# Loading x in chunks on the weights' queue, later column sums, and a block mask read from PSUM

**Profiler page.** The page is one execution under the profiler, slowest core; times in us unless marked ns, Lnnn a source line. Parts: engine busy times, 40 slices in busy tenths (PEclk is TensorE's granted clock), DMA queues, the critical chain, the costliest instruction groups (busy, mean ns, idle before and its releaser), DMA issues.

```text
span 1104.2 us, 11872 instructions; the slowest of 8 cores (1098.2 to 1104.2 us)
## 1 busy us (share of the span) xinstructions
PE 940.1 (85%) x4639; PEld 439.1 (40%) x4688; DVE 653.0 (59%) x715; ACT 45.3 (4%) x65; POOL 10.5 (1%) x20
## 2 busy tenths in 40 slices
PE   0037387999999999999994998989989898989994
PEld 0013133444444444444452553444434343434442
DVE  3444027777777777775625456574655556575554
ACT  0000000000000000000001000000000000001111
POOL 2000000000000000000000000000000000000000
PEclk9999697999999999999997999999999999999997
DMA  9999909999999999999332402104041302303335
GB/s 241 277 278 277 257 4 304 286 308 302 299 307 307 296 302 306 291 308 213 84 44 24 39 24 24 21 29 39 29 39 29 37 7 35 28 29 124 138 138 210
DMA packets 29766, 174.93 MB, mean 158 GB/s; under 512 B 2960, under 2 KB 3088, under 8 KB 10256
## 3 DMA queue, kind: packets, MB, share of 16 engines
q1 hardware_dynamic: 24192, 157.30, 43.4%
q0 software_dynamic: 5376, 16.78, 13.5%
q10 hardware_dynamic: 144, 0.10, 0.1%
HBM read 190.94 MB, written 16.78 MB: 188 GB/s over the span
## 4 chain that ended last, share of the span: by engine, by line
PE 76%; DVE 10%; DMA 7%; issue 3%; another core or an unknown queue 2%; ACT 2%; DVEq 0%; SPq 0%; ACTq 0%; POOLq 0%
PE ps L591 36%; PE ps L619 32%; PE ps L574 4%; DMA mring<-maskn 3%; DMA wring<-wt 2%; DVE mring L334 2%; DMA mring<-pk 2%; ACT mring L494 1%; PE ps L624 1%; DVE crbf L268 1%; PE ps L630 1%; DVE xa L400 1%; DVE wbf L396 1%; DVE wbf L386 1%
## 5 line engine op out<-in xcount | busy, mean ns | idle before, releaser
L591 PE MATMUL ps<-xa,wbf 128*128 128x512 bf16 x1756 | 389.1, 381 | 1.9
L591 PEld LDWEIGHTS ps<-xa,wbf 128*128 128x128 bf16 x1792 | 174.7, 98 | 208.9 <-issue 3.8
L619 PE MATMUL ps<-mring,h 128*128 128x512 fp8e3 x768 | 190.8, 383 | 0.0
L619 PE MATMUL ps<-wring,h 128*128 128x512 fp8e3 x768 | 174.6, 382 | 0.0
L268 DVE TENSOR_REDUCE crbf<-mring 128x64 bf16<-128x2048 int32 x64 | 143.9, 2281 | 42.2 <-DMA mring<-maskn 42.1
L293 DVE TENSOR_TENSOR wbf<-wring,em 128x2048 bf16<-128x2048 f32 x62 | 139.3, 2285 | 20.6 <-DMA wring<-wt 11.4
L305 DVE TENSOR_TENSOR h<-ps,xa 128x512 bf16<-128x512 f32 x64 | 43.7, 690 | 152.9 <-PE ps L591 115.9
L386 DVE SCALAR_TENSOR_TENSOR wbf<-ps,wring 128x512 f32<-128x512 f32 x64 | 44.2, 690 | 147.4 <-PE ps L619 126.7
L619 PE MATMUL ps<-wbf,h 128*128 128x512 fp8e3 x512 | 116.4, 383 | 0.0
L619 PEld LDWEIGHTS ps<-wring,h 128*128 128x128 bf16 x768 | 75.2, 99 | 91.0 <-issue 4.1
L619 PEld LDWEIGHTS ps<-mring,h 128*128 128x128 bf16 x768 | 74.9, 99 | 85.7 <-issue 2.8
(11 more groups left out here) (55 smaller groups left out, 261.8 us busy)
## 6 DMA issues: line engine op xcount, KB each, us to landing
mring<-maskn SPq DMA_DIRECT2D x64, 1024.0 KB, 11.0
wring<-wt SPq DMA_DIRECT2D x64, 1024.0 KB, 12.0
out<-wbf SPq DMA_DIRECT2D x16, 1024.0 KB, 5.3
xa<-xT POOLq DMA_DIRECT2D x8, 1024.0 KB, 85.3
mring<-pk POOLq DMA_DIRECT2D x8, 1024.0 KB, 15.6
wring<-scr SPq DMA_DIRECT2D x8, 256.0 KB, 3.2
wring<-bir SPq DMA_DIRECT2D x8, 256.0 KB, 3.6
wbf<-zpr SPq DMA_DIRECT2D x8, 256.0 KB, 4.1
```

Of the source, the lines that this page charges most:

```text
L591: mm = e.matmul(ps[k % 6][:, :], wcols(v, c), xa[:, SC * c + HW * hf: SC * c + HW * (hf + 1)], start=(ci == 0), stop=(ci == C - 1))
L619: mm = e.matmul(ps[n % 3][:, :], hw, qf[ob % 3][:, qo: qo + HW], start=(c == 0), stop=(c == C - 1))
```

**Starting point.**

| what | before |
|---|---|
| time, median of 3 runs | 1105.08 us |
| profiled execution: time; span of its slowest core | 1105.96 us; 1104.2 us |
| TensorE matmul, VectorE, ScalarE busy | 940.1, 653.0, 45.3 us |
| `reduce_mask` (L268), 64 times | 2281 ns each |
| multiply (L293), 62 in `wbf` | 2285 ns each |
| ScalarE cast of the sums (L494), 7 after 563 us | 1898 ns each |
| DMA moved | 174.93 MB |
| of this, by GpSimd's queue (x, bf16 side) | 16.78 MB |

**Task.**

```python
def _L0_attn_ref(data, weight, mask):          # data (2, 4096, 4096), weight and mask (4096, 4096)
    block_mask = mask.reshape(nb, 32, kb, 32).astype(jnp.float32).sum(axis=(1, 3)) > 0
    elem_mask = jnp.repeat(jnp.repeat(block_mask, 32, axis=0), 32, axis=1)
    return jnp.einsum('bsk,nk->bsn', data, weight * elem_mask.astype(weight.dtype))

def _L0_ffn_ref(x, weight_packed, scale, zero_point, bias):
    low = (weight_packed & 15).astype(jnp.float32)
    high = (weight_packed >> 4 & 15).astype(jnp.float32)
    w = (jnp.stack([low, high], axis=1).reshape(OUT, IN) - zero_point) * scale
    return jnp.einsum('bsi,oi->bso', x, w) + bias

x = _layernorm(x + _L0_attn_ref(x, weight, mask))
x = _layernorm(x + _L0_ffn_ref(x, weight_packed, scale, zero_point, bias))
```

**Change tried.** x comes as 32 fp32 chunks of 0.5 MB by SyncE's queue, in one order with masks and weights, into six landing slots in the part of `h` not yet written; ScalarE casts each to `xa`. The order of loads and of VectorE's work is new: the first eight masks and six weight tiles come ahead of x, and later each step t has four masks and then four weight tiles. The expanded mask stays in PSUM, in banks 6 and 7 by turns, and the multiply reads it there; `em` and its copy are gone. Block sums and expansion of a step stand in the second half of the odd column before. `unpack(0)` and `tree(0)` come behind all multiplies. The column sums of the next block come behind tile 3 instead of 2, and the last ones behind the first tile of block 7 instead of block 6.

```diff
+        def xland(c):
+            o = (4 + 2 * (c % XS)) * CS // 2
+            return hf32[:, o: o + SC]
...
+            def load_x(c):
+                if c >= XS:
+                    e.wait_ge(s_xc, c - XS + 1)
+                e.dma_start(out=xland(c), in_=xT_r[c]).then_inc(q_x[c % XS], 16)
...
-            for n in range(4):
+            for n in range(8):
                 load_mask(n)
-            for n in range(4):
+            for n in range(6):
                 load_w(n)
-            for n in range(4, 8):
-                load_mask(n)
-            load_w(4)
-            load_w(5)
+            for c in range(28):
+                load_x(c)
             load_w(6)
             load_w(7)
-            for n in range(8, 14):
-                load_mask(n)
-            for i in range(3, C):
-                if i + 1 < C:
-                    load_w(2 * i + 2)
-                    load_w(2 * i + 3)
-                if (i + 4) // 2 < NP:
-                    n = 4 * ((i + 4) // 2) + 2 * (i % 2)
+            load_mask(8)
+            load_mask(9)
+            for c in range(28, C):
+                load_x(c)
+            load_mask(10)
+            load_mask(11)
+            for n in range(8, 12):
+                load_w(n)
+            for t in range(3, NP):
+                for n in range(4 * t, 4 * t + 4):
                     load_mask(n)
-                    load_mask(n + 1)
+                for n in range(4 * t, 4 * t + 4):
+                    load_w(n)
...
-            for g in range(XPIECES):
-                n = C // XPIECES
-                e.dma_start(out=xa[:, n * SC * g: n * SC * (g + 1)].rearrange(
-                    "p (i s) -> p i s", s=SC), in_=xT_r[g]).then_inc(q_x[g], 16)
...
-                        bass.AP(em, 128 * ((v // 2) % 2), [[256, 128], [8, 16], [1, 8], [0, 16]]),
+                        bass.AP(ps[6 + (v // 2) % 2], 0, [[HW, 128], [8, 16], [1, 8], [0, 16]]),
...
+            for t in range(3, NP):
+                reduce_mask(4 * t)
+                reduce_mask(4 * t + 1)
+                evict(2 * t - 2)
+                reduce_mask(4 * t + 2)
+                reduce_mask(4 * t + 3)
+                block_mask(t)
+                mult(2 * t)
+                evict(2 * t - 1)
+                mult(2 * t + 1)
+            unpack(0)
+            tree(0)
...
-                e.copy(em[:, 128 * (t % 2): 128 * (t % 2 + 1)],
-                       ps[7][:, 0:128]).then_inc(s_em, 1)
+
+            for c in range(C):
+                e.wait_ge(q_x[c % XS], 16 * (c // XS + 1))
+                e.copy(xa[:, SC * c: SC * (c + 1)], xland(c)).then_inc(s_xc, 1)
...
+                        if hf == 1 and v % 2 == 1 and t < NP:
+                            if ci == 0:
+                                block_sums(t)
+                            if ci == 8:
+                                expand(t)
...
-                if ob < 6 and tt == 2:
+                if ob < 6 and tt == 3:
                     column_sums(ob + 1)
-                if ob == 6 and tt == 0:
+                if ob == 7 and tt == 0:
                     column_sums(7)
```

More of the change, by code:

```diff
@@ L34 @@
       [(ob, tt) for tt in range(NT) for ob in (6, 7)]
-XPIECES = 8
+XS = 6
 def _perm(d):
@@ L60, in build_program @@
     t_out = nc.dram_tensor("out", [SC, D], F32, kind="ExternalOutput")
-    xT_r = t_xT.ap().rearrange("(g i p) s -> g p i s", i=C // XPIECES, p=128)
+    xT_r = t_xT.ap().rearrange("(c p) s -> c p s", p=128)
     with ExitStack() as st_:
@@ L77, in build_program @@
         wbf = sb("wbf", 3 * D, BF16)
-        em = sb("em", 256, BF16)
         zb = sb("zb", 256, BF16)
@@ L106, in build_program @@
         stg = [bf32[:, 0:2048], bf32[:, 2048:4096]]
+        hf32 = h.bitcast(F32)
+        def xland(c):
+            o = (4 + 2 * (c % XS)) * CS // 2
+            return hf32[:, o: o + SC]
         ident = cst[:, 0:128]
@@ L122, in build_program @@
         q_cst = sem("q_cst")
-        q_x = [sem("q_x%d" % i) for i in range(XPIECES)]
+        q_x = [sem("q_x%d" % i) for i in range(XS)]
         q_m = [sem("q_m%d" % i) for i in range(3)]
@@ L130, in build_program @@
         s_one = sem("s_one")
+        s_xc = sem("s_xc")
         s_red = sem("s_red")
@@ L134, in build_program @@
         s_eps = sem("s_eps")
-        s_em = sem("s_em")
         s_mul = sem("s_mul")
@@ L278, in block_mask @@
                     zb[:, 128 * k: 128 * (k + 1)].rearrange("p (a b) -> p a b", b=8),
-                    bass.AP(ps[6], 0, [[HW, 128], [0, 16], [1, 8]]), 0.0,
+                    bass.AP(ps[6 + k], 0, [[HW, 128], [0, 16], [1, 8]]), 0.0,
                     dmask.rearrange("p (a b) -> p a b", b=8),
@@ L287, in mult @@
                     if par == 0:
-                        e.wait_ge(s_em, v // 2 + 1)
+                        e.wait_ge(s_eps, v // 2 + 1)
                         if v >= 4:
@@ L420, in _ @@
             e.memset(epsc[:], 1e-5).then_inc(s_one, 1)
-            for n in range(4):
+            for n in range(5):
                 reduce_mask(n)
             block_mask(0)
+            for n in range(5, 8):
+                reduce_mask(n)
             mult(0)
+            block_mask(1)
             mult(1)
-            for n in range(4, 8):
-                reduce_mask(n)
-            block_mask(1)
             mult(2)
             mult(3)
-            for n in range(8, 14):
-                reduce_mask(n)
+            reduce_mask(8)
+            reduce_mask(9)
             evict(0)
             evict(1)
[L435 to L453, removed]
+            reduce_mask(10)
+            reduce_mask(11)
+            block_mask(2)
+            evict(2)
+            mult(4)
+            evict(3)
+            mult(5)
+            e.memset(bass.AP(h, 128, [[C * CS, 128], [TS, C * NT], [1, 1]]),
+                     1.0).then_inc(s_hone, 1)
+            for t in range(3, NP):
[10 more added lines that the diff above has]
+            tree(0)
+            evict(C - 2)
             evict(C - 1)
@@ L529, in block_sums @@
                 e.wait_ge(s_red, 4 * t + 4)
-                if t >= 1:
-                    e.wait_ge(s_z, t)
-                else:
+                if t >= 2:
+                    e.wait_ge(s_mul, 4 * t - 4)
+                if t == 0:
                     e.wait_ge(q_cst, 16)
@@ L535, in block_sums @@
                     o = 128 * ((2 * t + i) % 4)
-                    mm = e.matmul(ps[6][:, 0:8], crbf[:, o: o + 128], g8[i],
+                    mm = e.matmul(ps[6 + t % 2][:, 0:8], crbf[:, o: o + 128], g8[i],
                                   start=(i == 0), stop=(i == 1))
@@ L542, in expand @@
                 e.wait_ge(s_z, t + 1)
-                if t >= 1:
-                    e.wait_ge(s_em, t)
                 k = t % 2
-                e.matmul(ps[7][:, 0:128], esel, zb[:, 128 * k: 128 * (k + 1)],
+                e.matmul(ps[6 + k][:, 0:128], esel, zb[:, 128 * k: 128 * (k + 1)],
                          start=True, stop=True).then_inc(s_eps, 1)
@@ L553, in column_sums @@
                 else:
-                    e.wait_ge(s_em, NP)
+                    e.wait_ge(s_mul, 4 * NP)
                     e.wait_ge(s_one, 2)
@@ L567, in _ @@
             for c in range(C):
-                if c % (C // XPIECES) == 0:
-                    e.wait_ge(q_x[c // (C // XPIECES)], 16)
+                e.wait_ge(s_xc, c + 1)
                 for v in range(3):
@@ L579, in _ @@
             for v in range(3, C):
-                t = (v + 2) // 2
-                if v % 2 == 0 and t < NP:
-                    block_sums(t)
+                t = (v + 1) // 2
                 for hf in range(2):
@@ L595, in _ @@
                             mm.then_inc(s_acc, 1)
[L596 to L599, removed]
             for n, (ob, tt) in enumerate(SEQ):
```

**Forecast.** It took the first half as bound by data, then TensorE, with TensorE waiting 39.7 us for the sums' cast in the second. Gains of 20 + 32 = 52 us gave 1053 us, between 1038 and 1072.

**Effect.** Change in run time: -7.1%.

The changed kernel takes 1027.17 us (median of 4 runs, 1025.60 to 1027.79) against 1104.95 for the kernel before (median of 4): the ratio is 0.9294, with a 95% interval of 0.9278 to 0.9310. That is 78 us less, faster than the whole forecast range.

What follows compares the result with a forecast made beforehand.

Steps and rivals of the forecast that it cites:

- 20 + 32 = 52 us: Whole kernel: 20 us from an earlier second half, 32 us from shorter waits for the column sums' cast.
- the rate of the first stage: Columns 0 to 2: 35.7 MB at 303 GB/s take 118 us, so the product ends 18 to 20 us earlier.
- the price of the waits: Second layer: of 39.7 us in 7 waits for the sums' cast, 24 go plus 8 of the longest 16.
- the toll for the lost lead: First layer: lost DMA lead and longer VectorE order per column pair cut the gain from 28 to 20 us net.
- the rival: Slower outcome: 14 later column pairs each stall 5 us on reduce, mask and multiply; 70 us, about 1123 us; chance of slower 0.03.

**Why the prediction was wrong.**

**The main cause.** Two gains, one in each layer, make up the 78 us. In the first layer the last chunks of x come with fewer mask and weight bytes ahead of them, and columns 0 to 2 end at 119.8 us in place of 148.1. TensorE's wait of 9.7 us for mask reductions before column 4 goes too; the two traces put that down to the new places of the block sums and of VectorE's reductions, which no run put back by themselves. Together the second layer starts 39.1 us earlier. Taking the column sums one tile later gives another 41.2 us there. With the column sums alone put back the kernel took 0.9656 of the time before and not 0.9294, which is 40 us; the other 38 us are what that kernel still gains.

**Right: where the time would come from.** The prediction named both places, the order of the bytes ahead of the last x chunk and the 39.7 us of waits for the sums' cast. It said that the mask in PSUM would not matter, and the multiply takes 2284 ns with it, 2285 without. It forecast 20 + 32 = 52 us, however, and the runs show 39.1 + 41.2 between the two profiled spans. Three steps were off, by some 8 to 10 us each: the rate of the first stage, a toll that was not paid, and the price of the waits.

**Wrong step, the rate of the first stage.** The prediction priced the 35.7 MB up to the end of x at 303 GB/s, the rate of columns 3 to 31, and took that for "nearly all the queues gave"; the row has a DMA share of 0.96. That makes 118 us. Two things in the profile speak against it. The late stretch is bound by TensorE (79.58 of 80 us busy), so 303 is what it asks for: after the change the same stretch moves 304 GB/s at a share of 0.88. The Trainium skill (Perfetto Trace Analysis, "Identifying the Most-Contended Engine") says to judge DMA by HBM utilization and not by occupancy, and the trace agrees, with one rate at two shares. And the early stage of the kernel before was faster than its row says:

```profile
20.00:110.00 90.00, 29.77 (x124) 12.54 (x126) 43.14 (x21) 1.81 (x3) 0.00 (x0) 0.98 1.03 278
```

This row of before counts x as the bf16 bytes that land, 8.39 MB, while 16.78 MB are read. (The 16.78 MB that the table of before gives for GpSimd's queue are 8.39 of x and 8.39 of packed weights.) The page shows 174.93 MB moved before and 183.33 after, with 190.94 MB read from memory in both. By queue, 19.61 MB of masks and weights and 5.36 MB of x landed in these 90 us; with x counted twice, as it is read, that is 337 GB/s. The changed kernel, which casts on ScalarE and so counts everything, shows 327. At 327 GB/s the 35.7 MB take 109 us, and the last four chunks began at 111.7. Their 24 matmuls took 8.2 us, much of it at a granted clock of 0.50, which the prediction had allowed for. So the product ended 28.3 us earlier, not 18 to 20.

The same rate prices the gain itself. By the time x was complete, at about 140 us, the kernel before had also loaded 27 tiles of masks and weights, 28.31 MB, and so had read 45.1 MB. The changed kernel reads 35.7 MB up to there; the 9.4 MB between them are 29 us at 327 GB/s, an estimate from these numbers.

That it was the order and not the new queue was tried. With x sent by GpSimd's converting queue in the new order the kernel took 0.9295 of the time before, the same as the change, and columns 0 to 2 ended at 123.0 us. With 5.24 MB of masks and weights moved ahead of the last four chunks, they ended at 138.2. On the chip of these two runs the loads of the changed kernel bring that end to 122.0. The second run is 16.1 us behind it, where 5.24 MB at the 322 GB/s of that chip are 16.3, and it took 15.5 us more in all.

**Wrong step, the toll for the lost lead.** The prediction took 8 us off (28 became 20) because the loads would no longer run ahead of TensorE and VectorE's new order might stall it. Columns 3 to 31 took 404.1 us; their 1,856 matmuls at the 0.2158 us that the traces show at full clock are 400.5. TensorE waited 1.7 us for mask reductions in that stretch, against 9.7 before, and for no weight tile: the stretch asks for 304 GB/s, under the 327 of the first stage.

**Mis-sized, the column sums.** The prediction counted idle time alone: 39.7 us, less 8 that would stay. 6.1 stayed, and for the reason that it gave: VectorE waited for one load of packed weights (15.99 us), and TensorE for the epilogue behind it. So 33.6 us of waiting went, close to the forecast 32. The rest is in the matmuls behind each wait. These are pieces of the chain of the kernel before, after its longest wait: the load of packed weights, the cast, the column sums, then single matmuls (start, length, what).

```profile
573.57 17.29 DMA mring<-pk
...
604.39 1.91 ACT mring L494
...
606.92 1.49 PE ps L557 x3
608.41 0.43 PE ps L619
...
610.97 0.43 PE ps L619
...
611.51 0.21 PE ps L619
```

A matmul over 512 columns takes 0.43 us at first and 0.21 later; TensorE had stood idle for 16.0 us before. The granted clock is 0.50 (1.2 GHz) from 607.0 to 611.4 us and 1.00 (2.4 GHz) from 612.0 on. The Trainium skill (TensorE: Matmul & The Clock Gate, "Wait — 56ns, not 53.3ns?") gives 426.7 and 215.7 ns for the two, and the trace agrees. A shorter wait shows it too: behind one of 4.33 us the granted clock was 0.50, and three column-sum matmuls took 631 ns on average, against the 380 ns that all of them take after the change. Over the second layer TensorE was busy for 486.96 us at a mean granted clock of 0.96 before, and 479.13 at 0.98 after, with the same 2,585 matmuls in the records. So 7.8 us of slow clock went with the waits, and 33.6 + 7.8 = 41.4 accounts for the 41.2.

```profile
563.00:1104.00 541.00, 486.96 (x2585) 234.59 (x2591) 317.27 (x496) 37.91 (x47) 3.71 (x7) 0.96 0.26 56
```

```profile
524.00:1023.00 499.00, 479.13 (x2585) 232.81 (x2591) 317.15 (x496) 37.90 (x47) 3.69 (x7) 0.98 0.27 60
```

The first of these two rows is the kernel before, the second the one after; the idle time of TensorE falls from 54.0 to 19.9 us, and its busy time falls beside it.

**What the rival missed.** The prediction's slower outcome needed 5 us of stall for each of 14 later pairs of columns, 70 us in all, from the chain of reduction, block mask and multiply. That chain fits: TensorE waited for it twice, for at most 1.0 us, which makes the 1.7 us above.

**What to carry to other kernels.**

Time the end of a load stage by the bytes that must lie ahead of its last consumer, at a rate taken from a stretch that the loads themselves bound; a stretch that an engine bounds shows what it asks for, however high the DMA share. Check first whether the GB/s are bytes read or bytes landed, since a converting transfer halves the count. Price a wait of TensorE as its idle time plus the slow-clock matmuls behind it, which here added 7.8 us to 33.6.

**What the runs showed of the hardware.**

DMA share depends on more than bytes: 303 and 304 GB/s showed shares of 0.96 before and 0.88 after, on the slowest cores, with the same tiles and queue but another order of masks and weights; why was not tried. Turning fp32 into bf16 on the way cost next to nothing: with 32 converting chunks by GpSimd's queue, columns 0 to 2 ended at 123.0 us, and on the same chip at 122.0 with plain fp32 loads and a cast of about 1044 ns each on ScalarE. And a multiply that read its mask from PSUM took 2284 ns, against 2285 from a bf16 copy in SBUF.
